# Projection weights loaded at other points of two depthwise-convolution loops, their splits at other packs, and four packs of phase rows fetched in one transfer in image 1

## The edit

In image 0 the two weight loads are issued after step 8 of the loop instead of step 5. In image 1 they are issued before the loop, right after the filters' last accumulation, instead of after step 0; behind them one transfer fetches the rows of packs 14 to 17, and the loop then fetches pack k + 18 at step k instead of pack k + 14. The high splits move from packs 12 and 14 to packs 9 and 12, the low splits from packs 15 (two of them), 16 and 17 to packs 15, 16, 17 and 20 (one each).

```diff
+TOGETHER = 4
...
-W1_LOAD_AT, W1_HIGH_AT, LAST_ROWS_AT = (5, 0), 12, 23
+W1_LOAD_AT, LAST_ROWS_AT = 8, 23
 SECOND_AT = tuple(range(12, 12 + 4 * CT, 2))
-W1_HIGHS = {W1_HIGH_AT: (0, 1), W1_HIGH_AT + 2: (2, 3)}
-W1_LOWS = {W1_HIGH_AT + 3: (0, 1), W1_HIGH_AT + 4: (2,), W1_HIGH_AT + 5: (3,)}
-W1_DONE_AT = W1_HIGH_AT + 5
+W1_HIGHS = {9: (0, 1), 12: (2, 3)}
+W1_LOWS = {15: (0,), 16: (1,), 17: (2,), 20: (3,)}
+W1_DONE_AT = max(W1_LOWS)
...
         def rows_landed(i, which):

-            one_by_one = 0 if which < WHOLE[1] else (X_PACKS if which < CT else XS_PACKS if which == CT else 1)
+            one_by_one = 0 if which < WHOLE[1] else (
+                X_PACKS - TOGETHER + 1 if which == WHOLE[1] else X_PACKS if which < CT else XS_PACKS if which == CT else 1)
             return 16 * (1 + i * (one_by_one or 1))
...
                 if i == 0:
                     fetch_rows(CT * X_PACKS, XS_PACKS)

+                def load_projections():
+
+                    sp.dma_start(W1f, w1T).then_inc(w1_in, 16)
+                    sp.dma_start(WR, WRT).then_inc(w1_in, 16)
+
+                if i:
+                    load_projections()
+                    fetch_rows(WHOLE[1] * X_PACKS, TOGETHER)
+
...
                     ahead = k + PAIR
-                    if i and k + WHOLE[1] * X_PACKS < PACKS - 1:
-                        fetch_rows(k + WHOLE[1] * X_PACKS, 1)
+                    if i and k + WHOLE[1] * X_PACKS + TOGETHER < PACKS - 1:
+                        fetch_rows(k + WHOLE[1] * X_PACKS + TOGETHER, 1)
...
-                    if k == W1_LOAD_AT[i]:
+                    if i == 0 and k == W1_LOAD_AT:
                         sp.wait_ge(b1_split, 1)
                         apart(sp)
-                        sp.dma_start(W1f, w1T).then_inc(w1_in, 16)
-                        sp.dma_start(WR, WRT).then_inc(w1_in, 16)
+                        load_projections()
...
-                    if k == W1_HIGH_AT:
+                    if k == min(W1_HIGHS):
                         v.wait_ge(w1_in, (i + 1) * 32)
```

## The program it belongs to

```python
x = x + _L0_conv_ref(_gn(x), ...)   # layer 0
x = x + _L1_conv_ref(_gn(x), ...)   # layer 1

def _L0_conv_ref(x, K_w, K_b, conv0_w, conv0_b, ln_w, ln_b, conv1_w, conv1_b):
    # 7x7 filters for every image and channel, made from the image itself
    key = jax.nn.softmax(key, axis=1)
    filters = jnp.einsum('bcn,bnk->bck', query, key).reshape(b, c, k, k)
    filters = jnp.einsum('bcij,oc->boij', filters, conv0_w) + conv0_b[None, :, None, None]
    ...                                 # layer norm, relu
    filters = jnp.einsum('bcij,oc->boij', filters, conv1_w) + conv1_b[None, :, None, None]
    # depthwise convolution of x with them (b * c groups)
    out = jax.lax.conv_general_dilated(x_r, wgt, window_strides=(1, 1), padding=[(pad, pad), (pad, pad)], ..., feature_group_count=b * c)

def _L1_conv_ref(x, WA, bA, WB, bB, WV, bV, WR, bR):
    # projections A, B, V (512 -> 3 x 128), two softmaxes, linear attention, projection back by WR
    out = jnp.einsum('cm,bmn->bcn', WR, Z) + bR[None, :, None]
```

## The kernel as it stood

| | |
|---|---|
| time, median of 3 runs | 745.42 us (745.03 to 745.94) |
| the profiled execution's own time | 746.35 us |
| its span on the slowest core (core 3) | 744.4 us |
| spans of the 8 cores | 729.9 to 744.4 us |
| busy: PE, DVE, ACT, POOL | 607.7, 543.8, 395.7, 242.2 us |
| the chain that ended last: PE, DVE, DMA | 57%, 20%, 6% |
| DMA moved | 144.40 MB, mean 194 GB/s |

### Profiler output for the unedited kernel

The page is one execution under the profiler, slowest core; times in us unless marked ns, Lnnn a source line. Parts: engine busy times, 40 slices in busy tenths (PEclk is TensorE's granted clock), DMA queues, the critical chain, the costliest instruction groups (busy, mean ns, idle before and its releaser), DMA issues.

```text
span 744.4 us, 19386 instructions; the slowest of 8 cores (729.9 to 744.4 us)
## 1 busy us (share of the span) xinstructions
PE 607.7 (82%) x7802; PEld 500.3 (67%) x7802; DVE 543.8 (73%) x1118; ACT 395.7 (53%) x880; POOL 242.2 (33%) x238
## 2 busy tenths in 40 slices
PE   0235762999999997999899695479999999799894
PEld 0235762989999964766444595479999996476541
DVE  5987844778989855997598865356898985584396
ACT  1778680334566657854676565033456665795400
POOL 3887050000334435422587402000033443542200
PEclk9999895999999999988788686599999999999998
DMA  8955997699797830860399899599999783000048
GB/s 260 313 217 207 229 251 219 172 263 236 206 220 173 198 105 0 274 236 1 97 301 312 280 322 270 140 291 262 241 299 233 177 183 114 1 1 1 1 169 283
DMA packets 142505, 144.40 MB, mean 194 GB/s; under 512 B 8656, under 2 KB 127952, under 8 KB 136656
## 3 DMA queue, kind: packets, MB, share of 16 engines
q1 hardware_dynamic: 107984, 126.12, 60.6%
q10 hardware_dynamic: 34432, 17.04, 8.6%
HBM read 82.32 MB, written 60.82 MB: 192 GB/s over the span
## 4 chain that ended last, share of the span: by engine, by line
PE 57%; DVE 20%; DMA 6%; ACT 6%; issue 4%; SPq 3%; POOL 2%; ACTq 0%; DVEq 0%; POOLq 0%
PE bank L1869 29%; PE bank L1889 16%; DVE N L1679 4%; PE bank L1789 3%; DVE N L1304 3%; PE bank L1809 2%; DVE TW L1549 2%; DVE RAW L1672 2%; PE bank L1878 2%; DVE ST L1342 2%; SPq L638 1%; DMA X<-x 1%; DVE VB L1549 1%; DMA TW<-convolved 1%; DMA out<-RAW 1%
## 5 line engine op out<-in xcount | busy, mean ns | idle before, releaser
L1869 PE MATMUL bank<-X,TW 128*128 128x120 f16 (+1 forms) x2016 | 126.6, 227 | 28.1 <-DVE TW L1549 25.4
L1889 PE MATMUL bank<-N 128*128 128x384 f16 x768 | 147.5, 342 | 0.0
L1869 PEld LDWEIGHTS bank<-X,TW 128*128 128x128 f16 x2016 | 122.5, 102 | 29.5 <-issue 29.5
L1869 PE MATMUL bank<-X,VB 128*128 128x120 f16 (+1 forms) x2016 | 118.8, 220 | 0.8 <-DVE VB L1549 0.6
L1869 PEld LDWEIGHTS bank<-X,VB 128*128 128x128 f16 x2016 | 114.8, 98 | 1.5 <-issue 1.4
L1889 PEld LDWEIGHTS bank<-N 128*128 128x128 f16 x768 | 78.0, 102 | 47.7 <-issue 1.5
L1099 ACT ACTIVATE YS<-bank,VB 128x128 f32<-128x128 f32 x128 | 48.2, 456 | 90.8 <-PE bank L1869 80.0
L803 POOL TENSOR_SCALAR N<-X,NRM 128x512 f32<-128x512 f32 x32 | 32.4, 1015 | 186.2 <-DVEq L1298 167.3
L1549 DVE COPY TW<-RAW 32x1536 f16<-32x1536 f16 x88 | 53.2, 605 | 33.2 <-DMA RAW<-filters 21.2
L1099 ACT ACTIVATE N<-bank,VB 128x128 f32<-128x128 f32 x128 | 48.2, 456 | 53.9 <-PE bank L1869 52.5
L943 ACT ACTIVATE N<-X,NRM 128x512 f16<-128x512 f32 (+1 forms) x80 | 62.9, 807 | 17.3 <-ACT YS L1099 7.9
(11 more groups left out here) (197 smaller groups left out, 1103.2 us busy)
## 6 DMA issues: line engine op xcount, KB each, us to landing
X<-x SPq DMA_DIRECT2D x16, 1024.0 KB, 15.6
X<-normalized SPq DMA_DIRECT2D x6, 2016.0 KB, 20.4
RAW<-filters SPq DMA_DIRECT2D x160, 64.0 KB, 4.6
normalized<-N SPq DMA_DIRECT2D x4, 2304.0 KB, 9.4
normalized<-N SPq DMA_DIRECT2D x8, 1152.0 KB, 15.6
convolved<-YS ACTq DMA_DIRECT2D x32, 256.0 KB, 5.9
convolved<-N ACTq DMA_DIRECT2D x32, 256.0 KB, 5.2
out<-RAW SPq DMA_DIRECT2D x16, 512.0 KB, 6.8
```

The source lines that it names most:

```text
L1869: mm = pe.matmul(o, lhs, rhs, start=(n == 0 and wl == 0 and xl == 0), stop=(n == len(blocks) - 1 and wl == 1))
L1889: mm = pe.matmul(o, pixels(1, t, nt, lo), wt[:, t, :], start=(fresh and t == tiles[0] and lo == 0 and wt is W1h), stop=(last and t == tile ...
```

## Measured

The edit hardly moved the run time (-0.43%).

The changed kernel took 742.66 us (median of 6 executions, 740.00 to 745.29) against 745.56 us for the kernel before (6 executions beside it): ratio 0.9957, 95% interval 0.9936 to 0.9977. That is 2.9 us or 0.4% faster; 743.4 us had been forecast.

The account below looks back on a forecast made before the run. TensorE was taken to set the pace over most of both convolutions, with gaps from late filter records or VectorE. Minus 1.5 plus 1 minus 2 plus 0.5 gave minus 2 us: 743.4 us, range 739 to 748.

Parts of the forecast that it names:

- The wait before pack 4: Image 1's convolution: with 1 MB gone ahead of pack 4's records, TensorE's 4.71 us wait shrinks by 3.5 us.
- The later start of image 1's convolution: Image 1's start: weights and rows carry the queue past the first filter store, adding 4.5 us to the 9.13 us wait.
- Image 0's weights behind the records of packs 8 to 11: Image 0's convolution: pack 8's records come about 3 us sooner, worth minus 1.5 us.
- the splits spread: Both convolutions: spread splits and no row fetches in steps 13 to 16 cut idle time near the splits, minus 1 us each.
- less 0.5 us: Image 0, pack 9: the high split may wait for its weights, though TensorE is two packs behind; plus 0.5 us.
- The rival: Image 1: store and small fetches wait for 2.2 MB, pack 4's wait stays; some 748 us; slower by over 0.2%: 0.25.

Follow-up runs that it names:

- second pair: Changed kernel and kernel before, each executed again without edits on two different chips; changed 738.96 us against 742.48, ratio 0.9961; kernel before 739.41 us in one execution.
- first pair: First traced executions of the changed kernel and of the kernel before; over 6 executions each 742.66 us against 745.56, ratio 0.9957.
- changed kernel run again: The changed kernel without further edit, executed again beside the kernel before on one chip: 738.96 us against 742.48, ratio 0.9961.
- kernel before run again: The kernel before, no edit, executed once more to see what differs between executions of the same program: 739.41 us in one execution.

## Afterwards

### Why the prediction was right, and which of its terms were not

**The main cause.** The kernel became 2.9 us faster because the 1 MB of projection weights no longer lies ahead of pack 4's filter records in image 1. Before, TensorE stood still for 4.5 us on the median core just before pack 4; with the weights issued ahead of the loop and nothing else changed, that wait was 0.0 us, image 1's convolution 4.6 us shorter (138.0 against 142.6), and the mean span of the cores 3.6 us (2.6 to 4.6) shorter, though TensorE's wait ahead of that convolution grew by 2.5 us. With only the four packs of rows fetched together the wait stayed (4.8 us) and the mean span grew by 1.8 us (1.0 to 2.5). With only image 0's weights later and the splits moved, the mean span shrank by 2.0 us (1.0 to 3.1).

**The total: right.** 743.4 us was forecast and 742.66 measured; minus 2.0 us forecast and minus 2.9 measured. That it came out so close is partly luck, as the terms missed in opposite directions: the removal of pack 4's wait gave about twice what had been put down for it, the splits gave next to nothing in image 1, and stalls that grew in image 1's filter stage stood in no term.

**The wait before pack 4, priced at minus 3.5 us of 4.71: undersized.** This is the step that missed most. The mechanism was right, but the whole wait went, and its removal gave more than its own length. These windows of the kernel before (core 3; length, busy PE, granted clock, DMA share, GB/s) show why:

```profile
492.00:496.00 4.00, 3.46 (x62) 1.00 1.15 238
496.00:500.00 4.00, 0.00 (x0) 0.90 1.19 265
500.00:504.00 4.00, 3.83 (x37) 0.50 1.16 286
504.00:508.00 4.00, 4.00 (x57) 0.74 1.06 288
508.00:512.00 4.00, 4.00 (x75) 1.00 1.14 216
```

```profile
500.17 6.97 PE L1869 MATMUL bank<-X,TW 128*128 128x128 f16 x72 [4.71 <-DVE TW L1549]
506.97 4.20 PE L1869 MATMUL bank<-X,VB 128*128 128x128 f16 x72
```

The granted clock was at the upper level (2.4 GHz), TensorE idled 4.71 us, and behind the gap it ran at half of that (1.2 GHz): pack 4 took 6.97 us instead of 4.20 (6.28 us on the median core). The gap thus cost 4.71 plus 2.8 us on this core, and 4.5 plus 2.1 us on the median core. The Trainium skill, "TensorE: Matmul & The Clock Gate", Part 1, says that the engine's default state is throttled and that activity releases it; the trace agrees (clock 0.50 for the first 37 matmuls behind the gap). In the changed kernel pack 4 takes 4.21 us and image 1's convolution 136.3 us instead of 143.0, that is minus 6.7: 4.5 of the wait and the rest nearly all of the clock behind it.

**The later start of image 1's convolution, priced at plus 4.5 us: about right in size, and right in its reason.** TensorE's wait for the first Toeplitz matrix grew from 8.8 to 12.7 us on the median core (plus 3.9; plus 4.4 in a second pair of traces), since the first filter store, 3.1 us before, took 7.66 us behind 2.2 MB. The forecast said that the bytes join SyncE's queue ahead of that store and carry it past its time. The landings bear this out. In all 24 core traces of the changed kernel (two executions) and of the kernel with the weights alone early, the store landed 0.5 to 0.7 us after the last transfer that SyncE had issued before it; in the kernel before it mostly had nothing to wait for and landed 3.1 us after its issue. With the weights asked for on ScalarE's queue the wait was 11.4 us, with SyncE's 11.5 (one execution each, on two chips). There the store landed 0.6 to 0.7 us after the second 2 MB of rows, which are ahead of it in SyncE's queue and which took 27.3 us from issue to landing instead of 22.0 to 23.0. The Trainium skill, "DMA: Bandwidth & Descriptors", section "Issuing engines are not separate DMA queues", says that transfers of all issuing engines run on the same 16 DMA engines and interleave; these two runs agree. The two parts cost 2.5 us (weights) and 3.3 us (rows) alone and only 3.9 to 4.4 us together.

**Image 0's weights behind the records of packs 8 to 11, minus 1.5 us, and the splits spread, minus 1 us in each image, less 0.5 us: about right in image 0, too much in image 1.** Image 0's convolution went from 137.7 to 136.3 us (137.6 to 135.1 in the second pair, only to 136.9 with this part changed alone), against minus 2.0 forecast; VectorE's wait of 4.15 us for pack 8's records is gone, and TensorE is busy for all 15 us between 160 and 175 us. In image 1 the gaps near the splits stayed at 3.0 and 2.9 us in the first pair of traces (2.8 and 2.1 in the second), where minus 1 was forecast. With the early weights alone they are 4.4 us (3.4 with the weights on ScalarE's queue), so the spread may make up for what the early weights cost there; but the full change differs from those kernels by the rows too, and one execution each doesn't settle it.

**What no term held.** Ahead of all this, in image 1's filter stage, TensorE's stalls without a releaser in the profile grew from 2.5 to 4.1 us on the median core (3.0 to 5.3 in the second pair). They grew as well (to 3.9 us) with image 0's weights and the splits changed alone, and little with the weights alone (3.0 us) or the rows alone (3.2). On every core the longest of these stalls ends shortly after a block of TensorE's instructions has arrived (shown in the last section). The whole stretch from the end of image 0's projections to TensorE's wait for the first Toeplitz matrix grew somewhat more, from 111.4 to 113.2 us (111.8 to 116.5 in the second pair; 114.8 us with image 0's weights and the splits alone). This took back at least part of what the clock behind pack 4's gap had given, so the total came out near the forecast.

**The rival.** A slower kernel, some 748 us, would have needed the later start without the gain before pack 4. Just that was seen with the rows alone: ratio 1.001 (0.9976 to 1.0045), mean span plus 1.8 us.

**What stays open.** Why the block of instructions that ends the stall in the filter stage is asked for later once image 0's weights and the splits have moved. And whether the whole change is better than its main part: the early weights alone shortened the mean span by 3.6 us (2.6 to 4.6), the whole change by 2.8 us (2.0 to 3.6), where the three parts add up to 3.8. The rows ahead cost 1.8 us alone, but a kernel with all of the change but them wasn't run.

### To carry to other kernels

When a loop's first steps wait for small fetches, look for large transfers with a late use among them: a megabyte ahead of the records held TensorE for 4.5 us. Price a gap of TensorE by the gap and by the clock behind it; here 4.7 us of idling cost 2.8 us more in the next 72 matmuls. Moving a load to another engine's queue doesn't move its bytes off the DMA engines, and a small store still waits for what its own queue holds; only moving the load in time helps, and then the stretch that it moves into pays (2.5 us here).

### What the runs showed of the hardware

- Behind a gap of 4.71 us TensorE's granted clock was half of what it had been, and behind one of 2.28 us (core 6 of the kernel before) pack 4 still took 5.82 us. A gap of 1.27 us and one of 0.29 us (cores 7 and 0 of the changed kernel run again, before pack 4) left that pack at 4.20 us.
- The load of w1T, issued in 0.36 us inside the loop, held SyncE for 5.54 us when it was issued right behind two transfers of 2 MB of small rows (5.5 to 8.4 us over the 8 cores of that execution). On ScalarE's queue its issue took 0.39 us on the slowest core, and the first filter store came as late (6.4 us after its issue against 6.6).
- A small store in SyncE's queue landed behind the large transfers ahead of it. In 44 of the 64 core traces the first filter store took over 3.2 us, and in all of these it landed 0.5 to 1.0 us after the last transfer that SyncE had issued before it. In the other 20 that transfer had landed at least 1.3 us earlier, and the store took 3.1 us.
- TensorE's stall in the filter stage ends with a block of instructions. Here are its lines on core 0 of the changed kernel run again, then what moved on the DMA queues from 440 to 449 us, and from the page of the same execution the queue of that block:

```profile
439.45 0.44 PE L1820 MATMUL bank<-TW,XS 128*128 128x98 f16 x8
444.27 1.01 PE L1800 MATMUL bank<-IDh,N 128*128 128x128 f16 x8 [4.38 <-issue]
```

```profile
DMA packets 2912, 2.24 MB, mean 249 GB/s; under 512 B 19, under 2 KB 2847, under 8 KB 2847
...
q8 instruction: 2, 0.03, 1.8%
```

```profile
PE 590.5 (80%) x7802; PEld 489.8 (66%) x7802; DVE 543.7 (74%) x1118; ACT 396.1 (54%) x880; POOL 244.1 (33%) x238
...
q8 instruction: 62, 1.02, 0.6%
```

  The engine stood for 4.38 us with nothing to wait for that the profile shows. Queue 8 brought 62 packets of 16 KB for TensorE's 7802 matmuls and as many weight loads, so about 250 instructions in each. One of these packets started 1.4 us after the stall began and took 1.5 us, and TensorE went on 1.5 us later. 63 of the 64 core traces (eight executions) have such a stall. In all 63 the longest one ended 1.2 to 1.9 us after a packet of queue 8 had arrived, and the later the packet started, the longer the stall was (correlation 0.99). On the median core the packet started 0.3 us before the stall in the kernel before run again (0.6 us in its first execution), and 1.6 us after the stall's start in the changed kernel run again (0.3 us in its first execution). In 58 of the 63 this stall stands before the same matmul, the 4767th of the core, and in the others 127 matmuls earlier. The Trainium skill, "Runtime: NRT & Kernel Launch", section "Instruction fetch mechanics", says that an engine's instructions are refilled in blocks over a DMA queue; the traces agree. What made the packet start later stays open. Small packets on the other queues don't explain it by their number: with the weights alone early 1988 packets moved in 436 to 444 us of core 0 and the stall was 1.92 us, against 271 packets in 434 to 442 us and 1.84 us in the kernel before run again.
